# The first layer of a four-layer graph network rebuilt: segment sums by a scan along the sorted edges

## The chip, the cores and the metric

The kernel runs on one core of a Trainium2 chip. The metric is the device time of one execution in microseconds (us). One execution was also recorded by the hardware profiler. The engines in its rows are PE (matrix multiply), PEld (its weight load), DVE (vector), ACT (scalar activations), POOL (here almost only the issuer of indirect DMAs) and SP (issuer of plain DMAs).

## What is computed

There are 50,000 nodes with 128 features and 25,000 edges `(src, dst)`, sorted by `dst`. Four layers follow each other, each with `x = layernorm(x + layer(x))`: a hypergraph convolution, an attention layer, a GIN layer and a SchNet layer. Only the first changes here:

```python
def _hconv(x, W, b, node_idx, edge_idx, hw):        # node_idx = src, edge_idx = dst
    x = x @ W.T
    D = segment_sum(hw[edge_idx], node_idx, num_segments=50000)
    Dinv = where(D > 0, 1.0 / D, 0.0)
    Bdeg = segment_sum(ones_like(edge_idx), edge_idx, num_segments=10000)
    Binv = where(Bdeg > 0, 1.0 / Bdeg, 0.0)
    e = segment_sum(Binv[edge_idx][:, None] * x[node_idx], edge_idx, num_segments=10000)
    out = segment_sum(Dinv[node_idx][:, None] * e[edge_idx], node_idx, num_segments=50000)
    return out + b
h = _hconv(x, W1, b1, node_idx, edge_idx, hw)
mu = h.mean(axis=0); var = h.var(axis=0)
h = gamma * (h - mu) * rsqrt(var + EPS) + beta
h = _hconv(h, W2, b2, node_idx, edge_idx, hw)
x = layernorm(x + h)
```

There are 10,000 hyperedges, but `dst` runs to 49,999. An edge whose `dst` is 10,000 or more adds to no hyperedge (the sum drops it), and when `e[edge_idx]` is read its index is clamped to 9,999. Since `dst` is 50,000 times the square of a uniform number, that is 1 - sqrt(0.2) = 55% of all edges: they all read one and the same row of `e`.

## The kernel before

The edges are padded to 196 tiles of 128 and worked on in 49 groups of U = 4 tiles. A phase (`with Phase(nc, ...)`) owns its buffers and semaphores and ends with a barrier of all engines, so the phases of the list below follow one another without overlap. In a phase each engine runs its own program; `pipelined(eng, last, steps)` interleaves the steps of several groups, a step with lead `n` working `n` groups ahead, and four buffers (`SLOTS`) are in turn. Indirect DMAs (`gather`, L124, and `scatter`, L128) take 128 row numbers from one column of the table `coli`, move 128 rows and are issued by POOL one after the other: one tile is one instruction.

The first layer before, in order, with the phase names as they stand in tensor names:

- `sort`: a bitonic sort on DVE of three words for each of 32,768 places (two orders by `dst`, one by `src`), `words` 128x768. PE turns the array over 14 times.
- `index`: decodes the sorted words, sends the keys through DRAM to fetch each key's neighbours, fills the table `E` (10,000x128) with zeros and writes the hyperedge weights as column 128 of `EW`; ends with 18 column arrays.
- `weights`: small tables for the later layers.
- `e1` (`sum_pass`, L556): for each tile POOL gathers rows of `x` by `src`; DVE compares the tile's keys with each other into a 0/1 matrix (`same`), PE multiplies it by the rows, so that each row holds the sum of its segment within the tile; ACT copies (L544) and stores these to `RAW`. Beside it runs `NodeNorm` for half the nodes (dense rows `x + b2`, layer norm, into `X`).
- `e1fix` (`fix_pass`): mends segments that cross tiles.
- `e1rows` (`hyper_rows`): loads `RAW`, divides by the count, scatters with POOL into `E` (L128). Beside it runs `Filter` (a part of the last layer, dense) for half its 98 groups.
- `e1join`: copies `E` to `EW`, 129 columns wide.
- `n1`, `n1fix`: the same segment sum in the order of `src`, rows of `EW` gathered by hyperedge number; `NodeNorm` for the other half beside it.
- `n1rows` (`node_rows`): divides, multiplies by `W1`, scatters to `X`, and sums for batch norm; `bn` makes scale and shift.
- `e2`, `e2fix`, `e2rows` (affine, other half of `Filter`), `e2join`, `n2`, `n2fix`, `n2rows` (multiply by `W2`, own rows of `x` gathered too, layer norm, scatter to `X`): the second convolution.

The later layers start at 2,978 us of the trace with `dense_1`. The segment sum that a later layer already uses (`Segments`, L2562 before and L2674 after) is a scan on DVE: features on partitions, edges along the row, and a flag row `going` that is 0 where a segment starts.

```python
dve.tensor_tensor_scan(self.sums[:, s], self.going[:, s], values, self.sums[:, before, U * P - 1:U * P],
                       ALU.mult, ALU.add).then_inc(self.summed, 1)
```

In L184 and L185 the sort's two halves of a compare are issued (a minimum, then a maximum), L213 flips signs, and L198 to L205 take the turned array out of PSUM.

Of the kernel before, what the change touches and what calls it, by code (L numbers as in the profile page):

```python
# [130 lines left out]

def sort_phase(nc, T, A):

    with Phase(nc, "sort") as f:
        raw = f.sb("raw", [P, 3, SORT_F], I32)
        keyf = f.sb("keyf", [P, 2, SORT_F])
        offs = f.sb("offs", [P, 2, SORT_F])
        top = f.sb("top", [P, 2, SORT_F], I32)
        words = f.sb("words", [P, 2, 3 * SORT_F])
        signs = f.sb("signs", [P, 8, SORT_F])  # L140
        signs_t = f.sb("signs_t", [P, 7, P])
        ident = f.sb("ident", [P, P])
        turned = f.ps("turned", [P, 2, 512])
        loaded, stage, turn, out = f.sem("loaded"), f.sem("stage"), f.sem("turn"), f.sem("out")
        block = f.block()
        turns = []

        @block.sync
        def _(sp):
            sp.dma_start(raw[:, 0, :], A["dst"]).then_inc(loaded, 16)  # L150
            sp.dma_start(raw[:, 1, :], A["src"]).then_inc(loaded, 16)
            sp.dma_start(raw[:, 2, :], A["edge_no"]).then_inc(loaded, 16)
            sp.dma_start(signs[:], A["sort_signs"]).then_inc(loaded, 16)
            sp.dma_start(signs_t[:], A["sort_signs_t"]).then_inc(loaded, 16)
            sp.dma_start(ident[:], A["ident"]).then_inc(loaded, 16)

        @block.vector
        def _(dve):
            n = 0

            def step(*ins):

                nonlocal n
                for x in ins:
                    x.then_inc(stage, 1)
                n += len(ins)
                dve.wait_ge(stage, n)

            dve.wait_ge(loaded, 96)
            step(dve.tensor_copy(keyf[:], raw[:, 0:2, :]))  # L170
            step(dve.tensor_scalar(offs[:], keyf[:], float(SPLIT), ENC_NEG, ALU.is_lt, ALU.mult))
            step(dve.scalar_tensor_tensor(top[:], keyf[:], ENC_ADD, offs[:], ALU.add, ALU.add))
            w0 = words[:, 0, :].bitcast(I32).rearrange("p (a f) -> p a f", a=3)
            step(*[dve.scalar_tensor_tensor(w0[:, a, :], top[:, k, :], 16, raw[:, pay, :],
                                            ALU.logical_shift_left, ALU.bitwise_or)
                   for a, k, pay in ((0, 0, 2), (1, 0, 1), (2, 1, 0))])
            cur = 0

            def compare(d):

                nonlocal cur
                a = words[:, cur, :].rearrange("p (g t d) -> p g t d", t=2, d=d)
                b = words[:, 1 - cur, :].rearrange("p (g t d) -> p g t d", t=2, d=d)
                step(dve.tensor_tensor(b[:, :, 0, :], a[:, :, 0, :], a[:, :, 1, :], ALU.min),  # L184
                     dve.tensor_tensor(b[:, :, 1, :], a[:, :, 0, :], a[:, :, 1, :], ALU.max))  # L185
                cur = 1 - cur

            turn_no = 0

            def turn_over(mask):  # L190

                nonlocal turn_no, cur
                turns.append((cur, n))
                turn_no += 1
                dve.wait_ge(turn, turn_no)
                new = words[:, 1 - cur, :]
                if mask is None:
                    step(dve.tensor_copy(new[:, 0:512], turned[:, 0, :]),  # L198
                         dve.tensor_copy(new[:, 512:768], turned[:, 1, 0:256]))
                else:  # L200
                    m = mask.unsqueeze(1)
                    step(dve.tensor_tensor(new[:, 0:512].rearrange("p (a q) -> p a q", q=P),
                                           turned[:, 0, :].rearrange("p (a q) -> p a q", q=P),
                                           m.to_broadcast([P, 4, P]), ALU.mult),
                         dve.tensor_tensor(new[:, 512:768].rearrange("p (a q) -> p a q", q=P),  # L205
                                           turned[:, 1, 0:256].rearrange("p (a q) -> p a q", q=P),
                                           m.to_broadcast([P, 2, P]), ALU.mult))
                cur = 1 - cur
# [3045 lines left out]
```

## Time and profile before

| what | value |
|---|---|
| median of 3 runs | 6422.41 us (6422.13 to 6434.59) |
| the profiled execution's own time | 6452.64 us |
| its span | 6450.9 us |
| busy share of the span | POOL 64%, DVE 52%, PE 50%, ACT 37% |
| first layer (start to 2,978 us) | 46% of the span |

The profiled execution was 30.2 us (0.47%) above the median of the runs. A phase appears in the trace as a stretch between two barriers; its busy times by engine are read from a table of windows. An indirect DMA's row on POOL is its issue there, and its packets appear in the queue `q0 software_dynamic`.

### The profile page before, as it was taken

What the parts mean: (1) busy time and instruction counts of PE and PEld (TensorE: products, weight loads), DVE (VectorE), ACT (ScalarE), POOL (GpSimd) and SP (SyncE); (2) the same over time, 40 slices, a digit from 0 to 9 for tenths busy, and PEclk for the clock granted to TensorE, in tenths of its full rate; (3) what the DMA queues carried; (4) which work ended last, traced back from release to release, by engine and by line L of the source; (5) the groups of instructions that cost most, each with busy time, mean ns of one, the idle gap of its engine ahead of it and who ended that gap; (6) DMA issues with size and microseconds to landing.
All of it is one profiled execution on the core that took longest, in us unless ns stands there. A gap on an engine that the chain in (4) does not pass through costs nothing. (4 is left out here: it accounts for less than half of the span.)

```text
span 6450.9 us, 77214 instructions
## 1 busy us (share of the span) xinstructions
PE 3255.0 (50%) x14028; PEld 2402.1 (37%) x14028; DVE 3346.7 (52%) x9118; ACT 2385.2 (37%) x7813; POOL 4137.4 (64%) x4005
## 2 busy tenths in 40 slices
PE   1136712374366133335997655397630244664665
PEld 0134412342344122224775444386630123443332
DVE  7454424442147013335996877676940575554544
ACT  0044313321123002224776888332420254564443
POOL 0175745476757566777732877475777377777777
PEclk9855555586555555557998787698875556776776
DMA  0595459733643794223777777597654594333432
GB/s 12 110 254 158 109 113 192 157 89 96 153 107 99 114 133 89 72 70 112 221 221 181 231 228 224 151 300 216 175 126 107 151 281 137 115 111 115 131 109 86
DMA packets 1414679, 944.74 MB, mean 146 GB/s; under 512 B 169250, under 2 KB 1306846, under 8 KB 1414418
## 3 DMA queue, kind: packets, MB, share of 16 engines
q1 hardware_dynamic: 999346, 568.73, 32.9%
q0 software_dynamic: 130384, 219.36, 15.6%
q10 hardware_dynamic: 284816, 155.37, 8.1%
q14 instruction: 110, 0.90, 0.0%
q8 instruction: 23, 0.38, 0.0%
HBM read 536.67 MB, written 457.15 MB: 154 GB/s over the span
## 5 line engine op out<-in xcount | busy, mean ns | idle before, releaser
L124 POOL DMA_INDIRECT att_got<-X1A,coli x392 | 467.7, 1193 | 323.9 <-DMA att_spare<-in_ident 188.7
L124 POOL DMA_INDIRECT n_sum_v<-EW,coli x392 | 385.8, 984 | 322.2 <-issue 114.2
L534 PE MATMUL n_sum_acc<-n_sum_v,n_sum_same 128*128 128x129 f32 x784 | 198.0, 434 | 605.2 <-DMA n_sum_v<-EW,coli 282.4
L124 POOL DMA_INDIRECT e_sum_v<-in_x,coli x196 | 194.6, 993 | 347.3 <-SPq L485 287.9
L534 PEld LDWEIGHTS n_sum_acc<-n_sum_v,n_sum_same 128*128 128x128 f32 x784 | 172.4, 324 | 630.8 <-issue 446.2
L1866 PE MATMUL att_d_ps_z<-Wzg,att_d_x_t 128*128 128x256 f32 x784 | 280.9, 521 | 227.3 <-ACT att_d_x_t L1876 115.9
L534 PE MATMUL e_sum_acc<-e_sum_v,e_sum_same 128*128 128x129 f32 x784 | 197.3, 436 | 352.4 <-issue 126.3
L534 PEld LDWEIGHTS e_sum_acc<-e_sum_v,e_sum_same 128*128 128x128 f32 x784 | 174.1, 328 | 376.9 <-issue 367.8
L1866 PEld LDWEIGHTS att_d_ps_z<-Wzg,att_d_x_t 128*128 128x128 f32 x784 | 196.4, 263 | 287.5 <-DVE att_d_z L1909 115.0
L124 POOL DMA_INDIRECT coli<-in_src_list,coli x196 | 248.5, 1268 | 68.1 <-issue 62.9
L124 POOL DMA_INDIRECT gat1sum_kept<-F,coli x196 | 203.9, 1040 | 124.7 <-POOLq L88 65.3
L128 POOL DMA_INDIRECT H<-gat1rows_res,coli x196 | 204.1, 1041 | 92.8 <-issue 63.7
L128 POOL DMA_INDIRECT E<-e2rows_mean,coli x196 | 201.4, 1027 | 84.9 <-issue 56.0
L128 POOL DMA_INDIRECT X<-gat_res,coli x196 | 202.6, 1033 | 82.1 <-issue 57.3
L128 POOL DMA_INDIRECT E<-e1rows_mean,coli x196 | 200.0, 1020 | 82.6 <-issue 57.6
L128 POOL DMA_INDIRECT X<-n1rows_res,coli x196 | 204.4, 1043 | 69.1 <-issue 58.2
L128 POOL DMA_INDIRECT X<-gin_res,coli x196 | 204.5, 1043 | 59.7 <-issue 58.8
L124 POOL DMA_INDIRECT e_sum_v<-X,coli x196 | 193.8, 989 | 76.2 <-issue 59.1
L128 POOL DMA_INDIRECT out<-sch_res,coli x196 | 201.5, 1028 | 59.7 <-issue 59.7
L124 POOL DMA_INDIRECT gin_x<-X,coli x196 | 199.6, 1019 | 59.7 <-issue 59.7
L124 POOL DMA_INDIRECT sch_x<-X,coli x196 | 198.9, 1015 | 59.8 <-issue 58.8
L128 POOL DMA_INDIRECT X<-n2rows_res,coli x196 | 195.8, 999 | 59.7 <-issue 59.7
(463 smaller groups left out, 11587.9 us busy)
## 6 DMA issues: line engine op xcount, KB each, us to landing
X1A<-dense_rows SPq DMA_DIRECT2D x98, 272.0 KB
H<-dense_res SPq DMA_DIRECT2D x98, 264.0 KB
RAW<-gat1sum_sums ACTq DMA_DIRECT2D x49, 520.0 KB
gat1rows_rows<-RAW SPq DMA_DIRECT2D x49, 520.0 KB
RAW<-e_sum_sums ACTq DMA_DIRECT2D x98, 258.0 KB
RAW<-n_sum_sums ACTq DMA_DIRECT2D x98, 258.0 KB
e_sum_krow<-keys SPq DMA_DIRECT2D x98, 256.0 KB
n_sum_krow<-keys SPq DMA_DIRECT2D x98, 256.0 KB
```

Of the source, the lines that this page charges most:

```text
L124: return pool.indirect_dma_start(out, None, table, bass.IndirectOffsetOnAxis(ap=index, axis=0))
L128: return pool.indirect_dma_start(table, bass.IndirectOffsetOnAxis(ap=index, axis=0), values, None, bounds_check=rows - 1, oob_is_err=False)
L534: m = pe.matmul(self.acc[s % 2][:, u, 0:self.w], self.same[:, s, u, :], self.v[:, s, u, :], start=True, stop=True)
L1866: t = pe.matmul(self.ps_z[s % 2][:, u, :], self.x_t[:, s, u * P:(u + 1) * P], self.S.Wzg[:], start=True, stop=True)
```

## The change

The table `RAW`, the scatters into `E`, the join and the mending are gone from the first layer. The phases are now:

- `sort` (two words a place: `dst` with the edge number, `dst` with `src`), `index` (decode, neighbours through DRAM; `Ends` finds by two scans and a small matrix product for each place the end of its segment and its length; no zero fills). It also makes three new words a place, with `src` as key.
- `source` (`source_phase`): DVE sorts those three words by `src`, while POOL gathers the 196 tiles of `x` by `src` into one big buffer, `early_x`, on chip.
- `e1` (`edge_stream` with `E`): PE turns `early_x`, DVE scans (`Segments.add_up`), PE turns back, ACT scales by 1/count (`BINV`), SP stores the means densely to `ED`, one row for each place of the order by `dst`. POOL gathers the 196 tiles of hyperedge weights (4 bytes a row). Then DVE sorts a third time (one word), and at the end the sums of the weights are made into `DINV`.
- `n1` (`node_stream`, `NodeNorm` half 0 beside it): POOL gathers `ED` by `EI`, the place of the edge's hyperedge in `ED`; for edges that drop out or clamp `EI` is one place for all. PE turns, DVE scans, PE multiplies by `W1`, ACT scales by `DINV` (L1417), squares (L1424), SP stores densely to `HS`, PE adds up for batch norm.
- `bn`; `e2` (`edge_stream`, `NodeNorm` half 1 beside it): POOL gathers `HS` by `HI`; ACT takes the turned rows with batch norm's scale and shift.
- `n2` (`node_stream`, layer 2): per group POOL issues 4 gathers of `ED`, 4 gathers of own rows of `x`, 4 scatters to `X1`, the gathers 8 groups ahead. `Filter` runs beside it for all 98 groups, two to each of the 49.

From `dense_1` on the two programs differ in names alone. The diff, cut to its core:

```diff
 def build(nc, A, out, upto=None):
...
         sort_phase(nc, T, A)
         index_phase(nc, T, A, S)
+        with ExitStack() as early:
+            E = Early(nc, early)
+            source_phase(nc, T, A, S, E)
+            edge_stream(nc, T, A, S, "e1", E=E)
         weights_phase(nc, A, S)
-        sum_pass(nc, T, S, "e1", 0, A["x"], SRC, C + 1, raw, "ones",
-                 norm=lambda f: NodeNorm(f, S, [A["x"]], S.b0[:], T["X1"], half=0))
-        fix_pass(nc, S, "e1fix", 0, raw, C + 1)
-        hyper_rows(nc, T, A, S, "e1rows", raw, T["E"], affine=False, half=0)
-        join_weights(nc, T, "e1join")
-        sum_pass(nc, T, S, "n1", 1, T["EW"], HYP, C + 1, raw,
-                 norm=lambda f: NodeNorm(f, S, [A["x"]], S.b0[:], T["X1"], half=1))
-        fix_pass(nc, S, "n1fix", 1, raw, C + 1)
-        node_rows(nc, T, A, S, "n1rows", raw, 1)
+        node_stream(nc, T, A, S, "n1", 1, lambda f: NodeNorm(f, S, [A["x"]], S.b0[:], T["X1"], half=0))
         batch_norm(nc, A, S)
-        sum_pass(nc, T, S, "e2", 0, T["X1"], SRC, C + 1, raw, "ones")
-        fix_pass(nc, S, "e2fix", 0, raw, C + 1)
-        hyper_rows(nc, T, A, S, "e2rows", raw, T["E"], affine=True, half=1)
-        join_weights(nc, T, "e2join")
-        sum_pass(nc, T, S, "n2", 1, T["EW"], HYP, C + 1, raw)
-        fix_pass(nc, S, "n2fix", 1, raw, C + 1)
-        node_rows(nc, T, A, S, "n2rows", raw, 2)
+        edge_stream(nc, T, A, S, "e2", norm=lambda f: NodeNorm(f, S, [A["x"]], S.b0[:], T["X1"], half=1))
+        node_stream(nc, T, A, S, "n2", 2, lambda f: Filter(f, T, A, S))
...
+def source_phase(nc, T, A, S, E):
...
+        @block.gpsimd
+        def _(pool):
+            for t in range(EDGE_TILES):
+                gather(pool, E.x[:, t, :], A["x"], S.coli[:, SRC, t:t + 1]).then_inc(picked, 16)
+            pool.wait_ge(picked, 16 * EDGE_TILES)
...
+            half = sorter.vector(dve, step)
...
+def edge_stream(nc, T, A, S, name, E=None, norm=None):
...
+            pipelined(sp, r.iters, [(0, store), (8, load_flags), *(norm.sync_steps(sp) if norm else [])])
...
+            if E:
+                for t in range(EDGE_TILES):
+                    gather(pool, E.hw[:, t:t + 1], A["hw"], S.coli[:, HYP, t:t + 1]).then_inc(picked, 16)
+                pool.wait_ge(picked, 16 * EDGE_TILES)
+            else:
+                r.pool_loop(pool, gathers=(x, T["HS"], HI, x_turned), ahead=0)
...
+            def add_up(i, s):
+                q = i * SLOTS + s
+                dve.wait_ge(x_turned if E else x_ready, done(q))
+                dve.wait_ge(backed, free(q))
+                seg.add_up(dve, i, s, ps_x[s % 2][:] if E else x_t[:, s])
...
+            half = sorter.vector(dve, step)
...
+                for u in range(U):
+                    t = act.activation(res[:, s, u, :], ps_b[s % 2][:, u * P:(u + 1) * P], ACT.Identity,
+                                       scale=S.colf[:, BINV, bass.ds(q * U + u, 1)])
...
+def node_stream(nc, T, A, S, name, layer, beside):
...
+            if first:
+                r.pool_loop(pool, gathers=(x, T["ED"], EI, x_turned))
+                return
...
+            ahead = 8
+            for q in range(-ahead, r.iters):
+                if q >= 0:
+                    r.scatter_group(pool, q, res, T["X1"], SCN, NP_)
+                g = q + ahead
+                if g < r.iters:
+                    r.gather_group(pool, g, x, T["ED"], EI, x_turned)
+                    pool.wait_ge(xb_ready, free(g))
+                    for t in range(g * U, g * U + U):
+                        gather(pool, own[:, g % SLOTS, t % U, :], A["x"], S.coli[:, NOD, t:t + 1]
...
+            run(pe, [(3, multiply), (5, turn), *([(0, count)] if first else [])], beside.tensor_steps(pe))
...
+            run(dve, [(4, add_up)] if first else [
+                (0, lambda i, s: ln.offset(dve, i, s)),
+                (2, add_own),
+                (4, add_up),
```

What POOL issues in the first layer, first before, from the first convolution's sum to the second's scatter (`e_sum_v`, `n_sum_v` are the gathered rows of the sums, `spare` a small DMA that primes a semaphore):

```order
L124 DMA e_sum_v<-in_x,coli 128x128 x196
...
L128 DMA E<-e1rows_mean,coli 10000x128 x196
...
L124 DMA n_sum_v<-EW,coli 128x129 x196
...
L128 DMA X<-n1rows_res,coli 50176x128 x196
...
L124 DMA e_sum_v<-X,coli 128x128 x196
...
L128 DMA E<-e2rows_mean,coli 10000x128 x196
...
L124 DMA n2rows_own<-in_x,coli 128x128 x20
L128 DMA X<-n2rows_res,coli 50176x128 x4
L124 DMA n2rows_own<-in_x,coli 128x128 x4
```

And POOL after, in the same stretch of the program:

```order
L124 DMA early_x<-in_x,coli 128x128 x196
...
L124 DMA early_hw<-in_hw,coli 128x1 x196
...
L124 DMA n_x<-ED,coli 128x128 x196
...
L124 DMA e_x<-HS,coli 128x128 x196
...
L119 DMA n_spare<-in_ident 1x16x1 x4
L124 DMA n_x<-ED,coli 128x128 x4
L124 DMA n_own<-in_x,coli 128x128 x4
...
L128 DMA X<-n_res,coli 50176x128 x4
```

Before, POOL issued nine sets of 196 (a second `n_sum_v` set stands ahead of `n2rows`); now it issues seven, of which the last three are interleaved by fours in one phase.

ACT in the loop of `n1`, one group, before (`n_sum_sums` is the copy of the sums, `n_norm` belongs to `NodeNorm`):

```order
L544 ACTIVATE n_sum_sums<-n_sum_acc 128x516
L546 ISA
L546 DMA RAW<-n_sum_sums 128x4x129
L827 REGISTER_ALU
L828 ACTIVATE n_stdnorm_<-n_mvnorm_,n_epsnorm_ 128x4
L857 ACTIVATE n_norm_res<-n_norm_z,n_shiftnorm_,n_rstdnorm_ 128x128 x4
L775 ISA
L775 DMA X<-n_norm_res 128x4x128
```

And one group of the same loop after (`n_res` are the scaled rows, `n_squares` their squares):

```order
L1417 ISA
L1417 ACTIVATE n_res<-n_ps_o,colf 128x128
L1417 ISA
L1417 ACTIVATE n_res<-n_ps_o,colf 128x128
L1424 ACTIVATE n_squares<-n_res 128x512
L873 ACTIVATE n_stdnorm_<-n_mvnorm_,n_epsnorm_ 128x4
L902 ACTIVATE n_norm_res<-n_norm_z,n_shiftnorm_,n_rstdnorm_ 128x128 x4
L820 ISA
L820 DMA X<-n_norm_res 128x4x128
```

The pair at L1417 stands four times in a group (two are shown). The one wide copy and its store give way to four scaled rows and a square; the store is now on SP's queue.

## Rows read from the trace of the kernel before

**Rows 1.** The page's busy times: us, share of the span, instructions.

```profile
PE 3255.0 (50%) x14028; PEld 2402.1 (37%) x14028; DVE 3346.7 (52%) x9118; ACT 2385.2 (37%) x7813; POOL 4137.4 (64%) x4005
```

**Rows 2.** Windows over the first layer's phases (start:end, length, then as labelled).

```profile
core 0: us, PE busy (x) PEld busy (x) DVE busy (x) ACT busy (x) POOL busy (x), PEclk, DMA share, GB/s
0.00:188.00 188.00, 21.59 (x84) 15.99 (x84) 147.87 (x282) 0.00 (x0) 0.21 (x4) 1.00 0.04 13
188.00:259.00 71.00, 6.50 (x28) 5.70 (x28) 21.07 (x52) 0.00 (x0) 0.00 (x0) 1.00 0.64 99
259.00:288.00 29.00, 3.88 (x14) 3.21 (x14) 11.46 (x53) 3.27 (x5) 0.00 (x0) 0.54 0.19 50
288.00:553.00 265.00, 100.89 (x392) 87.60 (x392) 142.78 (x588) 120.80 (x295) 194.63 (x196) 0.51 0.91 243
553.00:561.00 8.00, 2.04 (x8) 1.69 (x8) 0.48 (x2) 0.17 (x1) 0.00 (x0) 0.50 0.15 38
561.00:850.00 289.00, 190.59 (x490) 116.42 (x490) 120.89 (x295) 90.57 (x246) 202.03 (x200) 0.50 0.38 101
850.00:898.00 48.00, 0.00 (x0) 0.00 (x0) 0.00 (x0) 0.00 (x0) 0.00 (x0) 0.50 0.59 107
898.00:1250.00 352.00, 101.78 (x392) 87.84 (x392) 143.06 (x589) 120.82 (x295) 192.21 (x196) 0.50 0.96 183
...
1258.00:1543.00 285.00, 192.53 (x788) 118.20 (x788) 117.61 (x345) 61.07 (x100) 206.43 (x200) 0.85 0.29 82
1543.00:1550.00 7.00, 0.00 (x0) 0.00 (x0) 5.45 (x12) 0.40 (x1) 0.00 (x0) 0.50 0.10 29
...
2155.00:2457.00 302.00, 96.21 (x392) 84.56 (x392) 33.94 (x49) 29.45 (x49) 193.57 (x196) 0.52 0.93 130
...
2466.00:2978.00 512.00, 152.03 (x588) 119.30 (x588) 183.54 (x836) 120.55 (x296) 387.11 (x396) 0.51 0.25 71
```

**Rows 3.** POOL's lines from 0 to 2,978 us: busy, mean ns, idle before.

```profile
L124 POOL DMA_INDIRECT n_sum_v<-EW,coli x392 | 385.8, 984 | 322.2 <-issue 114.2 <-PE n_sum_acc L534 104.0 <-SPq L485 104.0
L128 POOL DMA_INDIRECT X<-n2rows_res,coli x196 | 195.8, 999 | 59.7 <-issue 59.7
L124 POOL DMA_INDIRECT n2rows_own<-in_x,coli x196 | 189.2, 966 | 59.9 <-issue 58.8 <-SPq L718 0.5 <-DVE n2rows_z L1218 0.3
```

**Rows 4.** DVE's lines by form in the sort, 12 to 186 us.

```profile
L184 DVE TENSOR_TENSOR sort_words<-sort_words 128x384 f32<-128x384 f32 x120 | 67.0, 558 | 4.1
L213 DVE TENSOR_TENSOR sort_words<-sort_words,sort_signs 128x768 f32<-128x768 f32 x8 | 7.7, 958 | 0.3
L202 DVE TENSOR_TENSOR sort_words<-sort_turned,sort_signs_t 128x512 f32<-128x512 f32 x7 | 4.8, 692 | 11.9 <-PE sort_turned L232 11.9
L199 DVE COPY sort_words<-sort_turned 128x256 f32<-128x256 f32 x7 | 2.9, 414 | 0.0
```

**Rows 5.** DMA queues in the sum of `e1`, 288 to 542 us: packets, MB, share of 16 engines.

```profile
q0 software_dynamic: 6214, 12.75, 20.3%
```

**Rows 6.** The same in the sum of `n1`, 898 to 1247 us.

```profile
q0 software_dynamic: 6272, 12.96, 42.5%
```

**Rows 7.** The same in the sum of `n2`, 2155 to 2442 us.

```profile
q0 software_dynamic: 6086, 12.61, 58.6%
```

**Rows 8.** The same in the attention's gathers of 544-byte rows, 3476 to 3960 us.

```profile
q0 software_dynamic: 9824, 21.40, 14.8%
```

**Rows 9.** Timeline in `dense_1` of the second layer: start us, us, instruction.

```profile
3105.31 1.23 DVE L1769 SCALAR_TENSOR_TENSOR dense_elu<-dense_grown,dense_pos 128x1024 f32<-128x1024 f32 x1 [0.24 <-ACT dense_grown L1730]
3105.42 1.93 POOL L124 DMA_INDIRECT coli<-in_src_list,coli  x1 [0.31 <-issue]
```

**Rows 10.** The tile `dense_elu`: ns min/median/max of its 98 writes.

```profile
L1769 DVE SCALAR_TENSOR_TENSOR dense_elu<-dense_grown,dense_pos x98: 1224/1226/1227, 2993.0 to 3464.9; 128x1024 f32<-128x1024 f32 x98
```

**Rows 11.** DVE's scan in the GIN layer, 5385 to 5920 us.

```profile
L2587 DVE TENSOR_TENSOR_SCAN gin_seg_sums<-gin_seg_going,gin_seg_sums,gin_v_t 128x512 f32<-128x512 f32 x49 | 62.9, 1283 | 31.8 <-ACT gin_v_t L2705 31.0
```

**Rows 12.** ACT's lines in `e1`, 288 to 553 us.

```profile
L857 ACT ACTIVATE e_norm_res<-e_norm_z,e_shiftnorm_,e_rstdnorm_ 128x128 f32<-128x128 f32 x196 | 80.0, 478 | 0.5 <-ACT e_sum_sums L544 0.5
L544 ACT ACTIVATE e_sum_sums<-e_sum_acc 128x516 f32<-128x516 f32 x49 | 29.4, 601 | 104.9 <-PE e_sum_acc L534 101.5 <-ACT e_norm_res L857 3.4
```

**Rows 13.** Timeline in `index`: DVE waits for the neighbours' keys.

```profile
241.90 0.69 DVE L359 TENSOR_TENSOR index_new<-index_key,index_prv 128x512 f32<-128x512 f32 x1 [45.26 <-DMA index_nxt<-keys]
```

More of the change, by code:

```diff
@@ L177, in _ @@
[L177 to L208, printed above, removed]
@@ L240, in _ @@
+            act.dma_start(T["sorted"], sorter.words[:, marks["half"], :]).then_inc(out, 16)
             act.wait_ge(out, 16)
@@ L439, in _ @@
-            sp.wait_ge(kept, 16 * 10)
-            with nc.allow_non_contiguous_dma(reason="a column of the table"):
-                sp.dma_start(T["EW"][:, C:C + 1], A["hw"]).then_inc(filled, 16)
-            sp.wait_ge(filled, (fills + 1) * 16)
-            for o in range(2):
-                sp.dma_start(prv[:, o, :], T["keys"][o, 0:SORT_N].rearrange("(p f) -> p f", p=P)
-                             ).then_inc(back, 16)
-                sp.dma_start(nxt[:, o, :], T["keys"][o, 2:SORT_N + 2].rearrange("(p f) -> p f", p=P)
-                             ).then_inc(back, 16)
@@ new lines, in _ @@
+            sp.wait_ge(stage, marks["key"])
+            neighbours(nc, sp, T, 0, key[:], guard, prv[:], nxt[:], kept, back)
+            with nc.allow_non_contiguous_dma(reason="two keys per partition"):
+                for h in range(2):
+                    sp.dma_start(T["last"][0].rearrange("(p h) -> p h", h=2)[:, h:h + 1],
+                                 key[:, h * P + P - 1:h * P + P]).then_inc(kept, 16)
+            sp.wait_ge(kept, 80)
+            sp.dma_start(last_row[:], T["last"][0:1, 0:EDGE_TILES].to_broadcast([HALF_T, EDGE_TILES])
+                         ).then_inc(tile_keys, 16)
@@ L550, in steps_of @@
[L550 to L567 removed]
+            sp.wait_ge(stage, marks["words"])
@@ L1152, in _ @@
             sp.dma_start(w[:], A[f"L0_W{layer}T"]).then_inc(r.weights, 16)
-            sp.dma_start(bias[:], A["L0_b2_rows"]).then_inc(r.weights, 16)
-            sp.wait_ge(r.weights, 32)
-            r.prime(sp, (masked, inverted, scaled, turned, turned_out, product, flag_set, squared, counted,
-                         *(ln.sems if ln else ())))
-            r.load(sp, [(rows, groups_of(raw))])
+            if not first:
+                sp.dma_start(bias[:], A["L0_b2_rows"]).then_inc(r.weights, 16)
@@ L1315, in _ @@
-            if layer == 1:
-                act.wait_ge(counted, r.iters + SLOTS)
-                act.activation(S.affine_sums[:, 0, :], ps_sum[:], ACT.Copy).then_inc(summed, 1)
-                act.activation(S.affine_sums[:, 1, :], ps_sq[:], ACT.Copy).then_inc(summed, 1)
+                act.wait_ge(r.ready, done(q))
+                act.activation(squares[:, s], res[:, s], ACT.Square).then_inc(squared, 1)
+            run(act, [(2, rows), (1, square)] if first else [
+                (1, lambda i, s: ln.by_logarithm(act, i, s)),
+                (0, lambda i, s: ln.scale(act, i, s, z, res, r.ready, r)),
+            ], beside.scalar_steps(act))
```

1120 lines of the change are left out of this document (602 added, 518 removed).

## The prediction

> **What bounds the kernel now.** The busy times of the page come first: POOL is the busiest engine with 64% [rows 1]. An average over four layers says little of one layer, so the windows of the first layer come next [rows 2]. They show three kinds of phase. In the gathers of `e1` and in the row phases (265, 289, 285, 512 us) POOL has 194 to 206 us of busy time for each 196 to 200 indirect DMAs. The POOL lines add the gap: 0.97 to 1.0 us busy and 59.7/196 = 0.30 of "issue" each, so 1.27 to 1.30 us from one indirect DMA to the next [rows 3]. 196 of these are 249 to 255 us, which is the length of such a phase less its start and end; `n2rows` has two sets and lasts 512. In the sums of `n1` and `n2` (352, 302 us) POOL has the same 193 us, but waits, and the DMA share is 0.96 and 0.93 [rows 2]: the DMA engines are the bound there. The third kind is pure latency: fix 8, join 48, `bn` 7, and `index` 71, of which DVE waited 45.3 us for the neighbours' keys, with only small DMAs and the zero fills of `E` in the queues [rows 2, 13].
>
> Why are the gathers of `n1` slow? A packet of q0 takes 0.203 x 16 x 254 / 6214 = 0.13 us of a DMA engine in `e1`, 0.425 x 16 x 349 / 6272 = 0.38 in `n1` and 0.586 x 16 x 287 / 6086 = 0.44 in `n2`, with 2.05 KB in each [rows 5 to 7]. It is not the odd row of 516 bytes: rows of 544 bytes take 0.148 x 16 x 484 / 9824 = 0.12 [rows 8]. What `n1` and `n2` alone have is that 55% of their edges read one row. The gathers by themselves fill 0.425 x 349 = 148 us of all engines in `n1`, the rest 0.535 x 349 = 187.
>
> **The change, part by part** (us; the new first layer against 2,978).
>
> Sort, two words: 144. The old sort took 174 for three words from 12 to 186. Of it 8 flips are 7.7 and 14 turns 14 x (0.69 + 0.41 + 1.7 of waiting for PE) = 39, so a pair of compares is (174 - 8 - 39)/120 = 1.06 [rows 4]. For two words a compare has 256 elements; a DVE operation of that size took 0.41 [rows 4], so I take 0.79 a pair. 120 x 0.79 + 8 x 0.7 + 14 x 2.0 = 129; start and end of the old phase (188 - 174 = 14) are kept.
>
> Index: 39. 71 less the wait of 45.3 leaves 26. The round trip of two small DMAs comes back without the fills ahead of it: `fix` does load, product and store in 8 [rows 2], so some 5; `Ends` and the new words are about 20 DVE operations of 0.3 to 0.4, so 8.
>
> Source: 279. POOL's 196 gathers stand against DVE's three-word sort (174, as before, plus decode and `Ends`, some 30, so 205). Undisturbed POOL needs 196 x 1.28 = 251 plus 4 and is the longer. But the sort is the one place where DVE operations with two SBUF inputs run back to back beside POOL. In `dense_1` an indirect DMA that started 0.11 after such an operation lasted 1.93 instead of 0.94, just beyond its end [rows 9]. The DVE operations did not grow: 1224 to 1227 ns in all 98 [rows 10]. So I charge POOL the rest of the running operation, about half of 0.55, here 0.2 to 0.25 for each gather: 118 gathers in 174, and 78 x 1.28 = 100 behind, so 274 plus 5. The bounds are 255 (no charge) and 300 (a full operation each time).
>
> The Trainium skill ("SBUF — State Buffer", section "SBUF: two separate sides") says that DVE and GpSimd share a port pair as an exclusive lock, taken by whichever starts first and held for its whole instruction, the other blocked, for a DVE operation with two SBUF inputs against a GpSimd one that reads SBUF. The row agrees where DVE was first; the constant 1224 to 1227 ns shows nothing of the other direction.
>
> `e1`: 270. POOL's 196 gathers of 4-byte weights at 1.28 are 251, with 8 of start and end; the stream (PE, one scan of 1.28 a group [rows 11], ACT four scaled rows of 0.48 as in [rows 12], one store) needs about 2.1 a group, 105 in all, and the one-word sort 120 x 0.54 + 8 x 0.41 + 14 x 1.55 = 90: 195 on DVE, hidden behind POOL. `DINV` needs all weights, so its tail of some 20 operations and four trips to PE lies behind: 10. If POOL's cover were gone, 205 to 215 would stand here.
>
> Weights 29 and `bn` 6, as before.
>
> `n1`: 348. Other engines per group (7.2 at 348): PE 192.5/49 = 3.9 of rows work less the division's turn, ACT 120.8/49 = 2.5 for `NodeNorm` and copy [rows 2, 12] less 0.6 plus four rows of 0.48 and a square of 0.6, so 4.4, to 4.8 with waits between; DVE 143/49 = 2.9 and a scan of 1.28, so 4.2 at most. All lie below POOL's 5.1. The DMA work stays: key rows give way to flag rows of the same 256 KB, the raw store (258 KB) to `HS` (256 KB), `NodeNorm` is the same, and `EI` still sends 55% of the edges to one row. So the DMA bound of 187 + 148 = 335 stays, and the phase with it, less the 129th column. The lower bound is POOL's, 263.
>
> `e2`: 269, the 265 of `e1` before (196 gathers, `NodeNorm` beside, DMA at 0.91) plus 4 for ACT's work in the chain: 4.75 a group against POOL's 5.1.
>
> `n2`: 767. 588 indirect DMAs at 1.29 = 759, and 8 for start and end. Nothing else is near 15.5 a group: PE 3.1 from `n2rows` (152/49) and 2 x 3.9 for two `Filter` groups (190.6/49 [rows 2], which included none of the sum) = 10.9 at most; DVE 183.5/49 = 3.7 and 2 x 2.5 = 8.7; ACT 2.5 and 2 x 1.85 = 6.2. DMA: 168 for the hot gathers (0.586 x 287 [rows 7]), 0.25 x 512 = 128 for `n2rows`, and 2 x 110 for `Filter`: 516 of 767. The gathers are eight groups ahead, 15.4 x 8 = 123 us of cover.
>
> Gone: four fixes (32), two joins (88), two sets of 196 scatters into `E`, and 32 us of `index`.
>
> Sum: 144 + 39 + 279 + 270 + 29 + 348 + 6 + 269 + 767 = 2151, 827 less than 2978. Everything from `dense_1` on is the same. Span 6450.9 - 827 = 5624, the profiled execution's own time 5626. That one was 30 above the median of the runs, so the median should be near 5600. Why the two differed I can't read; it is an offset carried over.
>
> **The rivals.**
>
> A. POOL's rate in `n1` (time 5515). If the cost of a packet in the old `n1` did not come from the one hot row but from the table `EW` or its rows, `n1` falls to 263: 85 less. For it: `n2` was slower by the packet than `n1` with less traffic, which a hot row alone does not explain. Against: the 544-byte rows at 0.12 [rows 8].
>
> B. DVE waits for POOL too (time 5720). If each indirect DMA also holds up the compares for its 0.95, `source` is no longer a maximum but nearly a sum: 196 x 0.95 = 186 on top of 205, less what still overlaps, so about 395, 120 more; `e1` would gain 20 at most, since its DVE side of 195 has 55 of slack. This is the lock of the Trainium skill's section read in both directions. Against: [rows 10], though one operation of 98 per stretch is thin evidence beside 240 of them back to back.
>
> C. A stream that waits (time 5700). Each group now passes PE, DVE, PE and ACT in turn; if one of these chains can't be kept four groups deep, `n1`, `e2` or `n2` run slower than POOL by 1 us a group: 49 each, 50 to 150 in all. PE at its lower clock (0.50 in most of these windows [rows 2]) makes this likelier in `n2`.
>
> D. Slower than before (time over 6435). In `n2` POOL, PE and DVE would have to follow one another: 15.4 + 10.9 + 8.7 = 35 a group, 1715 instead of 767, more than the 827 gained: 6540. It decides from 767 + 827 = 1594 on, 32.5 a group. The buffers in between make it very unlikely.
>
> **How the numbers follow.** The forecast case 5600 has 0.45 (5560 to 5650 on its own, from the bounds of `source` and 10 to 20 on `index`, `e1` and `sort`). A has 0.20, B 0.19, C 0.145, D 0.015. B and C may also add up, which the upper end holds in part. The range 5480 to 5740 leaves out about 2 in 10: A with `source` undisturbed below, C at its upper end or B with C above. The measurement of this kernel can tell about 0.2%, 13 us, from no change; only D or a case near it comes out there or slower: faster 0.98, same 0.005, slower 0.015.
>
> **What the changed profile would show.** The windows by phase: nine lengths against the nine terms. In `source`: POOL's mean above 1.1 us during the sort and 0.97 behind it, the sort's L184 unchanged at 558 (B would show its gaps grown and a sort of more than 250). In `e1`: DVE done before POOL. In `n1`: q0's packet price at 0.38 and a DMA share above 0.9 (A: 0.13, and POOL's idle time all "issue"). In `n2`: POOL busy 76% with "issue" the one reason for its gaps (C: waits for `x_turned` or `res`). What would make the prediction wrong most: the price of the hot row, the two-input operations beside POOL, and an `index` phase whose many small steps I counted but the trace of before doesn't show.

## The result and the profile after

The changed kernel takes 5597.55 us (5589.73 to 5611.2, 4 runs) against 6424.84 (6422.13 to 6434.59): a ratio of 0.871, 95% interval 0.869 to 0.873, or 827 us less. The forecast was 5600. That closeness is luck in part, for two misses cancel: the phases came to 28 us less than forecast, and the offset of 30 us that I subtracted belonged to one execution (see `b_again`). The windows by phase show the first part. They stand for sort, index, source, e1, weights, n1, bn, e2 and n2, in the columns of [rows 2].

```profile
core 0: us, PE busy (x) PEld busy (x) DVE busy (x) ACT busy (x) POOL busy (x), PEclk, DMA share, GB/s
0.00:142.00 142.00, 15.63 (x56) 10.03 (x56) 108.29 (x267) 0.00 (x0) 0.20 (x4) 1.00 0.05 16
142.00:182.00 40.00, 6.36 (x26) 5.42 (x26) 22.55 (x66) 0.00 (x0) 0.00 (x0) 1.00 0.20 52
182.00:458.00 276.00, 25.25 (x98) 18.71 (x98) 159.09 (x309) 0.00 (x0) 202.50 (x196) 1.00 0.21 57
458.00:718.00 260.00, 81.88 (x428) 64.38 (x428) 138.86 (x327) 56.99 (x197) 186.10 (x196) 0.63 0.36 106
718.00:747.00 29.00, 3.89 (x14) 3.21 (x14) 11.88 (x54) 1.98 (x4) 0.00 (x0) 0.50 0.19 50
747.00:1055.00 308.00, 242.11 (x1374) 238.04 (x1374) 170.43 (x590) 167.68 (x492) 187.45 (x196) 0.63 0.95 209
1055.00:1062.00 7.00, 0.00 (x0) 0.00 (x0) 1.66 (x11) 0.29 (x1) 0.00 (x0) 0.50 0.03 0
1062.00:1351.00 289.00, 97.99 (x392) 75.03 (x392) 167.20 (x590) 177.80 (x490) 206.12 (x196) 0.50 0.81 222
1351.00:2123.00 772.00, 481.59 (x1568) 343.55 (x1568) 346.92 (x1131) 285.32 (x786) 575.92 (x592) 0.54 0.38 97
```

| phase | forecast | measured |
|---|---|---|
| sort | 144 | 142 |
| index | 39 | 40 |
| source | 279 | 276 |
| e1 | 270 | 260 |
| weights | 29 | 29 |
| n1 | 348 | 308 |
| bn | 6 | 7 |
| e2 | 269 | 289 |
| n2 | 767 | 772 |
| sum | 2151 | 2123 |

Seven of nine are within 10 us. Two are not: `n1` is 40 shorter, `e2` 20 longer. From `dense_1` on, the span has 3473 us here (5596.3 less 2123.5) and had 3472 before (6450.9 less 2978.7): the gain lies in the first layer alone.

POOL's lines in three places tell most of the story. First `source` while DVE sorts (182 to 364 us) and after it (366 to 450), then `n1`, then `e2` (columns as in [rows 3]).

```profile
L124 POOL DMA_INDIRECT early_x<-in_x,coli x130 | 138.9, 1069 | 224.6 <-ACTq L86 182.1 <-issue 42.4
L124 POOL DMA_INDIRECT early_x<-in_x,coli x65 | 62.4, 959 | 19.8 <-issue 19.8
L124 POOL DMA_INDIRECT n_x<-ED,coli x196 | 187.5, 956 | 126.0 <-issue 53.3 <-SPq L763 40.2 <-PE n_ps_x L1338 32.5
L124 POOL DMA_INDIRECT e_x<-HS,coli x196 | 206.1, 1052 | 101.7 <-issue 55.5 <-SPq L763 42.3 <-PE e_ps_x L1190 4.0
```

A gather beside the sort lasts 1069 ns, behind it 959. In `n1` POOL waits 32.5 us for PE to free its buffers, and behind PE stand transfers: PE waits for gathered rows, ACT for the stores of `HS` (747 to 1050 us).

```profile
L1338 PE MATMUL n_ps_x<-identity,n_x 128*128 128x128 f32 x196 | 46.2, 382 | 25.9 <-DMA n_x<-ED,coli 24.2 <-DVE n_seg_sums L2699 1.7
L1417 ACT ACTIVATE n_res<-n_ps_o,colf 128x128 f32<-128x128 f32 x196 | 55.9, 368 | 144.4 <-DMA HS<-n_res 74.8 <-PE n_ps_o L1346 52.2 <-ACT n_norm_res L902 9.8
```

In `e2` POOL hardly waits, but each of its gathers lasts 1052 ns. The "SPq" and "ACTq" terms are the time since the phase before. The queue of the gathers in `n1`, 747 to 1050 us, beside [rows 6]:

```profile
q0 software_dynamic: 6272, 12.86, 36.4%
```

A packet takes 0.364 x 16 x 303 / 6272 = 0.28 us of a DMA engine, not the 0.38 that I carried over.

### The profile page after: what moved, and what is told of

Read it like the earlier page. It is cut to its first block and busy times, and to the rows that moved or that the text cites. A ratio compares the mean times of both kernels' runs of the same rounds, so it can differ in the third digit from the quotient of the medians.

```text
span 5596.3 us, 73887 instructions
## 1 busy us (share of the span) xinstructions
PE 3064.5 (55%) x13902; PEld 2320.4 (41%) x13902; DVE 3326.8 (59%) x8911; ACT 2407.9 (43%) x8201; POOL 3721.5 (66%) x3601
## 5 line engine op out<-in xcount | busy, mean ns | idle before, releaser
L124 POOL DMA_INDIRECT n_x<-ED,coli x392 | 381.7, 974 | 185.7 <-issue 113.0
L124 POOL DMA_INDIRECT early_x<-in_x,coli x196 | 202.5, 1033 | 244.7 <-ACTq L86 182.1
L124 POOL DMA_INDIRECT e_x<-HS,coli x196 | 206.1, 1052 | 101.7 <-issue 55.5
L1054 DVE TENSOR_SCALAR n_flt_cut<-n_flt_ps,n_flt_be 128x256 f32<-128x256 f32 x98 | 47.4, 484 | 378.8 <-PE n_flt_ps L988 378.8
L128 POOL DMA_INDIRECT X<-gat_res,coli x196 | 200.0, 1020 | 83.0 <-issue 56.7
L1338 PE MATMUL n_ps_x<-identity,n_x 128*128 128x128 f32 x392 | 97.9, 398 | 268.1 <-DMA n_x<-ED,coli 263.4
L128 POOL DMA_INDIRECT X<-n_res,coli x196 | 193.0, 985 | 67.3 <-issue 58.5
L124 POOL DMA_INDIRECT early_hw<-in_hw,coli x196 | 186.1, 949 | 73.2 <-issue 62.6
L124 POOL DMA_INDIRECT att_got<-H,coli x196 | 185.0, 944 | 70.2 <-issue 57.6
L124 POOL DMA_INDIRECT n_own<-in_x,coli x196 | 186.6, 952 | 59.7 <-issue 59.1
L1822 PE MATMUL dense_ps_o<-W2x,dense_elu 128*128 128x132 f32 x1568 | 202.3, 283 | 1.5 <-DVE dense_res L1890 1.5
```

The source lines that it names most:

```text
L124: return pool.indirect_dma_start(out, None, table, bass.IndirectOffsetOnAxis(ap=index, axis=0))
L128: return pool.indirect_dma_start(table, bass.IndirectOffsetOnAxis(ap=index, axis=0), values, None, bounds_check=rows - 1, oob_is_err=False)
L1054: dve.tensor_scalar(self.cut1[:, s], self.ps_1[s % 2][:, 0:n], self.be1[:, 0:1], CAP, ALU.add, ALU.min).then_inc(self.cut1_ready, 1)
L1338: t = pe.transpose(ps_x[:, u * P:(u + 1) * P], x[:, s, u, :], S.ident[:])
L1822: t = pe.matmul(ps_o[:, u, 0:H2W], elu[:, s, c, u * P:(u + 1) * P], S.W2x[:, c, :], start=(c == 0), stop=(c == 1))
```

## The experiments

Twelve kernels ran. The first five ask about `n1`, `n2` and the shared row. A "packet" below is the mean over all packets of q0, as above; half of them have 4 bytes and take 9 ns each, the others have 4096 (4128 in the kernel before).

**a_spread**: no shared row, in the changed kernel.

```diff
-            step(dve.scalar_tensor_tensor(tmp[:], ends.back[:], none[:, 3:4], hyper[:], ALU.add, ALU.mult))
-            step(dve.tensor_scalar(ei[:], tmp[:], none[:, 2:3], None, ALU.add),
+            step(dve.tensor_tensor(tmp[:], ends.back[:], ends.flat[:], ALU.subtract))
+            step(dve.tensor_tensor(tmp[:], tmp[:], hyper[:], ALU.mult))
+            step(dve.scalar_tensor_tensor(ei[:], tmp[:], -1.0, ends.flat[:], ALU.add, ALU.add),
```

> The changed kernel, but an edge whose dst is 10,000 or more reads the row of ED at its own place instead of the one shared row; its output therefore differs from the reference in those edges' terms. One more vector operation in index, all else the same. Theory 1 (the shared row is what makes the gathers of n1 dear): the packets of q0 in n1 fall from 0.28 us of a DMA engine by the queue's share to about 0.13 as for the rows of x, 40 to 50 us of all 16 engines less, and n1 falls from 308 to 260 to 268, POOL's rate; n2 stays at 773 because POOL sets it. Rival (the price is the queueing of packets at a DMA share of 0.95, whatever they read): the packet stays above 0.24 and n1 at 300 or more.

Measured: 5565.2 us. `n1` has 273 us; the window 747 to 1020 and its q0 row:

```profile
747.00:1020.00 273.00, 237.02 (x1374) 233.36 (x1374) 168.37 (x592) 169.73 (x491) 188.95 (x196) 0.64 0.86 235
q0 software_dynamic: 6272, 12.86, 18.0%
```

A packet is 0.13 us, and 35 us of the phase are gone, so the shared row is worth 35 us in `n1` after the change. `n1` stopped at 273, not 260 to 268: POOL's 196 gathers end at 996 us, and a drain of 24 follows. `n2` stayed at 772, as POOL's rate says.

**b_spread**: the same question to the kernel before.

```diff
-                 dve.tensor_scalar(arr[:, 9, :], bits[:, 2, 1, :], float(N_HYPER - 1), None, ALU.min),
+                 dve.tensor_scalar(arr[:, 9, :], bits[:, 2, 1, :], 0.199, float(N_HYPER - 1), ALU.mult, ALU.min),
```

> The kernel before, but the hyperedge number that is gathered in n1 and n2 is 0.199 times dst instead of dst clamped to 9,999, so that no row is shared by 55% of the edges; the output differs from the reference. Theory 1 (shared row): n1's sum falls from 352 to 265 to 310 and n2's from 302 to 258 to 265, the packets of q0 from 0.38 and 0.44 to 0.13 to 0.20. Theory 2 (rows of 516 bytes at a pitch of 516 bytes are the dear part): both lengths stay within 15 us of 352 and 302.

Measured: 6324.6 us against 6429.5, ratio 0.984 (0.981 to 0.987). From the first gather of `n1` to the mending's product it took 354.1 us in [rows 2]'s trace and takes 270.1 here (896.3 to 1166.4); in `n2` the same stretch took 298.8 and takes 262.7. Its q0 row, 896 to 1155 us:

```profile
q0 software_dynamic: 6272, 12.96, 20.8%
```

**b_pitch**: rows of 512 bytes, the shared row kept.

```diff
-        sum_pass(nc, T, S, "n1", 1, T["EW"], HYP, C + 1, raw,
+        sum_pass(nc, T, S, "n1", 1, T["E"], HYP, C + 1, raw, "ones",
...
-        sum_pass(nc, T, S, "n2", 1, T["EW"], HYP, C + 1, raw)
+        sum_pass(nc, T, S, "n2", 1, T["E"], HYP, C + 1, raw, "ones")
```

> The kernel before, but n1 and n2 gather rows of E (512 bytes at a pitch of 512) instead of EW (516 bytes at 516), with a column of ones for the weights, as e1 does; the shared row stays. The hyperedge weights are thereby left out. Theory 1 alone (shared row): n1 and n2 stay within 10 us of 352 and 302. Theory 2 (the odd pitch makes a shared row dearer): n1 falls to about the 308 of the changed kernel and n2 by 20 or more, the packets of q0 in n1 from 0.38 to about 0.28.

**b_again**: the kernel before, unchanged.

> The kernel before, unchanged, for a second profile of it. The first one's execution was 28 us above the median of its runs. Theory (the time of the phases with the shared row varies from one execution to the next): the second profile is within 15 us of the median, and what it has less lies in the sums of n1 and n2, 352 and 302 in the first. Rival: profiled executions of this kernel are always some 30 us longer, and the phases are as before.

These two are read together. `b_pitch` takes 6418.4 us, ratio 0.9985 (0.997 to 1.000); `b_again` 6425.3, its profiled execution 6429.2. The same stretch of `n1` takes 343.1 us in `b_pitch` and 344.0 in `b_again`, that of `n2` 290.0 and 290.6. The q0 rows of their `n1` (889 to 1230 and 895 to 1238 us):

```profile
q0 software_dynamic: 6272, 12.86, 39.3%
```

```profile
q0 software_dynamic: 6272, 12.96, 41.7%
```

So neither the odd pitch nor the table `EW` shows in the length of the two phases (a packet in `n1` is 0.34 us in `b_pitch` and 0.36 in `b_again`), and Rival A's cause falls. Of the 7 us by which the first layer of `b_pitch` is shorter than that of `b_again`, under 2 lie in these two sums. Against the first profile alone `b_pitch` would have looked 11 us faster in `n1`; the second profile of the unchanged kernel shows that 10 of these are the difference between two executions. It also explains most of the offset. The first layer ended at 2978.7 us in the first profile and at 2954.4 in the second. Of these 24 us, 10 are in the sum of `n1` and 8 in that of `n2`: in these two executions it is mainly the phases with the shared row that differ.

**a_noown**: 392 indirect DMAs in `n2` instead of 588.

```diff
-                    pool.wait_ge(xb_ready, free(g))
-                    for t in range(g * U, g * U + U):
-                        gather(pool, own[:, g % SLOTS, t % U, :], A["x"], S.coli[:, NOD, t:t + 1]
-                               ).then_inc(own_in[g % SLOTS], 16)
...
+                sp.wait_ge(xb_ready, free(q))
+                sp.dma_start(own[:, s], groups_of(A["x"])[q]).then_inc(own_in[s], 16)
```

> The changed kernel, but in n2 the own rows of x come by one plain load of consecutive rows a group instead of four indirect gathers; the wrong rows are added, so the output differs. It takes 196 of the 588 indirect DMAs from POOL in n2. If POOL alone sets n2 (my prediction): 392 x 1.29 + 14 = 520, from 773. Rival (PE with Filter beside it, 481.6 us busy in 783 at a clock of 0.54, is close behind): n2 stops at 560 to 640 and POOL's idle time is put down to others than issue.

Measured: 5482.3 us, `n2` 642. The window, and POOL's longest wait there (in total, times, longest):

```profile
1364.00:2006.00 642.00, 456.58 (x1568) 327.12 (x1568) 347.38 (x1131) 285.16 (x786) 395.34 (x396) 0.60 0.45 116
POOL X L128 <- ACT n_res L902: 126.6, 45, 11.6
```

and in the changed kernel, 1351 to 2115 us:

```profile
POOL n_x L124 <- issue: 59.7, 196, 0.3
POOL n_own L124 <- issue: 59.1, 194, 0.3
POOL X L128 <- ACT n_res L902: 8.8, 4, 4.6
```

POOL sets `n2` after the change, waiting for other engines 9 us in the loop. But the next limit is near: 642/49 = 13.1 a group, through the chain that ends in ACT's `n_res`, with `Filter` beside it, though PE is busy for only 9.3 of these. Which member of the chain sets these 13.1 was not tested. My sentence that nothing else is near 15.5 took PE's busy time (10.9) for its pace.

The next four ask about POOL, DVE and what is hidden.

**a_serial**: source's gathers behind the sort.

```diff
+            pool.wait_ge(stage, marks["key"])
             for t in range(EDGE_TILES):
                 gather(pool, E.x[:, t, :], A["x"], S.coli[:, SRC, t:t + 1]).then_inc(picked, 16)
```

> The changed kernel, but in source POOL starts its 196 gathers only when the sort and the decoding are done. Theory (an indirect DMA waits for the rest of a running DVE operation with two SBUF inputs, the sort never waits for POOL): the compares last the 558 and 551 ns and the sort the 174 to 175 us that they have with gathers beside; all but a few gathers last 0.944 us; source takes 178 + 196 x 1.245 + 8 = about 430 instead of 275. Rival (the lock works in both directions, DVE pays too): the sort alone is shorter than with gathers beside, by 10 us or more.

Measured: 5775.6 us, `source` 442 us. The gathers, and the sort's compares (ns min/median/max, first and last start):

```profile
L124 POOL DMA_INDIRECT early_x<-in_x,coli x196 | 186.2, 950 | 428.1 <-DVE source_key L225 365.6 <-issue 62.4
L157 DVE TENSOR_TENSOR source_words<-source_words x120: 557/558/560, 190.1 to 362.1; 128x384 f32<-128x384 f32 x120
```

and the compares of the changed kernel, with gathers beside them:

```profile
L157 DVE TENSOR_TENSOR source_words<-source_words x120: 557/559/619, 190.8 to 364.1; 128x384 f32<-128x384 f32 x120
```

Alone, the compares span 172.0 us; with 130 gathers beside them 173.3. The sort pays 1.3 us in all, the gathers pay 196 x (1.033 - 0.950) = 16 (1.033 is the mean of all 196 in `source`). Rival B is out. The Trainium skill ("SBUF — State Buffer", section "SBUF: two separate sides") has the lock held for the whole instruction by whichever starts first: the longer gathers agree with it in direction where DVE is first; the other direction is nearly absent from these rows, at 1.3 us for 130 gathers, and there the measurement decides.

**a_nohw**: what POOL covers in `e1`.

```diff
-                for t in range(EDGE_TILES):
+                for t in range(4):
...
-            dve.wait_ge(picked, 16 * EDGE_TILES)
+            dve.wait_ge(picked, 64)
+            step(dve.memset(E.hw[:, 4:EDGE_TILES], 1.0))
```

> The changed kernel, but in e1 POOL gathers the hyperedge weights of 4 tiles only, the others are set to 1 on DVE; the output differs. It uncovers what lies hidden behind POOL in e1. By the wait of 54.5 us that DVE has for the weights in the changed kernel, e1 falls from 261 to about 261 - 54 = 207 (stream and sort one after the other, then the tail). If the packets or POOL had slowed DVE's sort beside them, it falls to below 200.

Measured: 5540.1 us; `e1` is 199 us:

```profile
457.00:656.00 199.00, 75.85 (x428) 59.50 (x428) 138.51 (x328) 57.13 (x197) 3.79 (x4) 0.67 0.44 137
```

So 61 us of `e1` are POOL's alone; stream, sort and tail fit in 199, near the 205 to 215 of my sum, and were hidden as said.

**a_xt_psum**: the input of the scan in `e2` moved from SBUF to PSUM.

```diff
-            x_t = f.sb("x_t", [P, SLOTS, U * P])
+            x_t = f.ps("x_t", [P, SLOTS, U * P])
```

> The changed kernel, but in e2 ACT writes the turned rows (x_t) to PSUM instead of SBUF, so that the scan of 1.28 us a group has one input in SBUF and one in PSUM, as in e1 and n1. Nothing else changes, and the output is the same. Theory (POOL's indirect DMAs wait for DVE operations with two SBUF inputs, and the scan is the longest of them): POOL's mean in e2 falls from 1.052 to about 0.96 as in n1, 196 x 0.09 = 18 us, and e2 from 288 to 268 to 275; the kernel gets 12 to 20 us faster than the changed one, 5578 to 5586 at the same clock. Rival (e2 is slow for DMA, share 0.82, or for ACT's chain): e2 stays within 5 us.

Measured: 5581.7 us (5565.2 to 5591.6, 5 runs), ratio 0.868 (0.867 to 0.869) to the kernel before. POOL's line, and the window:

```profile
L124 POOL DMA_INDIRECT e_x<-HS,coli x196 | 190.3, 971 | 101.7 <-issue 58.5 <-SPq L763 42.3 <-PE e_ps_x L1190 0.9
1062.00:1335.50 273.50, 100.68 (x392) 73.81 (x392) 167.36 (x590) 177.61 (x490) 190.28 (x196) 0.50 0.86 235
```

The gather falls from 1052 to 971 ns, 196 x 0.081 = 16, and `e2` by 15.5. The scan itself lasts the same 1.28 us. So the place of one input buffer was what made these gathers 81 ns longer.

**a_early_norm**: half of `NodeNorm` beside `e1` instead of `n1`.

```diff
-            edge_stream(nc, T, A, S, "e1", E=E)
-        weights_phase(nc, A, S)
+            weights_phase(nc, A, S)
+            edge_stream(nc, T, A, S, "e1", E=E,
+                        norm=lambda f: NodeNorm(f, S, [A["x"]], S.b0[:], T["X1"], half=0))
...
-        node_stream(nc, T, A, S, "n1", 1, lambda f: NodeNorm(f, S, [A["x"]], S.b0[:], T["X1"], half=0))
+        node_stream(nc, T, A, S, "n1", 1, lambda f: Nothing())
```

> The changed kernel, but the first half of NodeNorm runs beside e1 instead of n1, with the weights phase ahead of e1; the output is the same. If DMA bandwidth sets n1 and POOL comes next: n1 falls from 308 to 258 to 265. e1's stream then has NodeNorm's DVE work of 2.9 us a group before the sort: 49 x 4.2 = 206 for the stream at least and 90 for the sort and 10 behind it, so e1 grows from 261 to 310 to 325. The sum is a draw, between -5 and +20 us. If ACT's wait for the stores of HS (74.8 us in n1) or the PE chain were the limit and not the DMA share, n1 stays above 290.

Measured: 5596.8 us (ratio 0.870, 0.868 to 0.871), a draw:

```profile
486.00:780.00 294.00, 106.31 (x428) 81.42 (x428) 243.15 (x868) 142.54 (x442) 188.68 (x196) 0.51 0.63 181
780.00:1054.00 274.00, 230.52 (x1370) 226.48 (x1370) 63.38 (x52) 81.39 (x245) 185.38 (x196) 0.67 0.74 141
```

The q0 row of `n1`, 780 to 1053 us:

```profile
q0 software_dynamic: 6272, 12.86, 39.4%
```

`n1` falls by 34 with the shared row in place, `e1` grows by 34 (less than the 49 I gave it at least). A packet still takes 0.394 x 16 x 273 / 6272 = 0.27 us, as dear as with `NodeNorm` beside it, but the DMA engines have less other work. So `n1`'s excess over 273 needs both, the row and the traffic beside it: take away either and POOL's rate and the drain are left.

The last three move the shared row and copy it; the output is kept.

**c_rows1, c_rows2, c_best**: the index of the copies (128 in `c_best`, 1 and 2 in the others), and the copying; `c_best` also has the edit of `a_xt_psum`.

```diff
+        "copies": (EP + 1 + j % P).astype(np.float32),
...
+            step(dve.tensor_tensor(tmp[:], ends.back[:], copies[:], ALU.subtract),
+                 dve.tensor_copy(S.hot[:], none[:, 2:3]))
+            step(dve.tensor_tensor(tmp[:], tmp[:], hyper[:], ALU.mult))
+            step(dve.scalar_tensor_tensor(ei[:], tmp[:], -1.0, copies[:], ALU.add, ALU.add),
...
+            gather(pool, v[:], T["ED"], S.hot[:]).then_inc(got, 16)
...
+            sp.dma_start(T["ED"][EP:EP + P, :], v[:]).then_inc(put, 16)
```

> The changed kernel with the shared row moved: after e1 and after e2 a small phase (one gather of 128 equal rows, one store) copies the row that the edges with dst of 10,000 or more share behind ED's 25,088 rows, and these edges read the copy at row 25,088; the output is the same. One copy here, so it is still one shared row at another address. Theory (one row that 13,800 gathers share is served one read after the other): n1 stays within 10 us of 308. If the address of the row decides its price (before, n1 took 352 with the row in another table): n1 moves by more than 10 us. The two small phases cost 7 to 12 us each.

> The same with two neighbouring copies of the shared row, edges taking turns. Theory (each row is served one read after the other, about 20 ns each by 287 us for 13,800 reads in n2 before): two rows halve it, the packet falls from 554 ns to 250 to 350 and n1 from 308 to 275 to 285. Rival (what is dear is a place in memory wider than a row, a bank or page): two neighbours are as dear as one, n1 stays at 300 or more.

> The changed kernel with 128 copies of the shared row and with e2's turned rows in PSUM (the edit of a_xt_psum); the output is the same. n1 falls to the 273 of a_spread (35 less), e2 to 273 (15 less), the two small phases cost 7 to 12 us each: 25 to 35 us faster than the changed kernel, 5562 to 5572 us. If all 128 copies lie where one is dear, n1 stays above 295 and the kernel at 5585 or more.

Measured: 5629.4, 5596.4 and 5585.8 us (5577.0 to 5592.2; ratio 0.869, 0.868 to 0.870). `n1` with `bn` takes 316.4, 280.2 and 283.5 us, where the changed kernel takes 315.4 and `a_spread` 280.7 (from the first memset of `n1` to that of `e2`). A packet of q0 takes 0.27, 0.12 and 0.12 us in the three. The rows of `c_rows1`, 760 to 1080 us, and of `c_rows2`, 760 to 1040 us, and the window of `n1` in `c_best`:

```profile
q0 software_dynamic: 6356, 13.05, 33.5%
q0 software_dynamic: 6274, 12.86, 16.8%
753.00:1029.00 276.00, 235.33 (x1370) 231.89 (x1371) 168.01 (x591) 169.82 (x491) 189.03 (x196) 0.64 0.83 233
```

This other address changes nothing; two neighbouring copies take away the whole excess. What is dear is one row, not a wider place in memory. Of the 4096-byte packets alone the mean is 554 ns in the changed kernel, and I had expected two copies to halve that (250 to 350 ns); it is 231, no more than the 242 of `a_spread`. So reads served strictly one after the other for each row, my theory there, give too high a number for two copies, and how a shared row costs time stays open.

The size of the excess is less sharp than its cause. Four more profiles have an `n1` that the edit did not touch: from memset to memset it takes 315.0 us in `a_xt_psum`, 318.9 in `a_nohw`, 321.4 in `a_serial` and 327.1 in `a_noown`. Over the 280.7 of `a_spread` that is 34 to 46 us; without the sharing three kernels lie between 280.2 and 283.5.

The two small phases cost some 7 us each. In the first layer `c_best` is 35 us shorter than the changed kernel (2088.4 against 2123.5), as expected, but its whole span only 21, and its 5585.8 misses the 5562 to 5572 that I gave it. From `dense_1` on it takes 3487 us instead of 3473. The first attention phase has 20 more (and the others a few less), counted from its first gather to the next phase's first copy: 704 us (2590.4 to 3294.8) instead of 685 (2626.9 to 3311.6). Its instructions are the same and as long; what differs is the queue that loads code, first `c_best`, 2590 to 3294 us, then the changed kernel, 2626 to 3310:

```profile
q14 instruction: 65, 0.53, 0.3%
```

```profile
q14 instruction: 14, 0.11, 0.1%
```

All three kernels with copies have 65 packets there; the changed kernel, `a_spread`, `a_xt_psum` and `a_early_norm` have 14 or 15. That the code's new place in memory makes a loop reload fits, but no run tested it. The two small phases and these later phases are also what puts `c_rows1`, where nothing is gained, behind the changed kernel. By the medians the fastest kernel that keeps the output is therefore `a_xt_psum`, 16 us (0.3%) ahead of the changed one; the intervals of the two ratios just touch (0.867 to 0.869, 0.869 to 0.873), and the 15.5 us in `e2` are the better evidence. `c_best` can't be told from either by its interval (0.868 to 0.870).

## Why the prediction was right, and where it was not

**The bound and the direction.** Seven sets of 196 indirect DMAs instead of nine, and no joins and fixes: borne out. From one to the next they take 1.27 us in `e1`, 1.30 in `n2`, 1.35 in `source` and 1.36 in `e2`. POOL sets `source`, `e1`, `e2` and `n2` (`a_serial`, `a_nohw`, `a_xt_psum`, `a_noown`), and `sort` and `index` were sized right from rows of other shapes. `source` came out within 3 us by two errors that nearly cancel: the charge for each gather beside the sort was twice too high (below), so that the last gather ended 265 us after the first began and not 274, and the end of the phase took 10 us and not 5.

**`n1`, 40 too long.** The step that failed is "the DMA bound of 187 + 148 = 335 stays". Of the two terms the 187 held: 0.594 x 303 = 180 after. The 148 did not: 0.364 x 303 = 110. The two still add up, to 290 of 303 us: what was wrong is that 148 was carried over from another loop. The cause that I named, the shared row, is shown (`a_spread`, `b_spread`, `c_rows2`), but its price differs from loop to loop: 0.12 to 0.14 us a packet without sharing or with copies, 0.27 to 0.28 in the new `n1`, with `NodeNorm` beside it or not, 0.36 and 0.38 in the two profiles of the old one, 0.44 in the old `n2`. The sharing cost 74 to 84 us in the old `n1` and costs 35 now (34 to 46 over all profiles). Why the same 55% of reads cost less in the new loop stays open: pitch (`b_pitch`) and address (`c_rows1`) are excluded.

PE was sized too low in the same phase: 3.9 us a group forecast, 242/49 = 4.9 measured, close to POOL's 5.1. It was not the limit, since POOL waits 0.3 us for PE in `a_spread` at the same PE work.

**`e2`, 20 too short.** "plus 4 for ACT's work in the chain" was the wrong place to look. I applied the wait of [rows 9] to the sort, where it was worth 0.11 us a gather and not 0.2 to 0.25, and left it out of `e2`, where the scan reads `x_t` from SBUF and is the longest DVE operation of the group: 16 us. The second miss is the drain. The gathers of the old `e1`, from which I took 265, and those of `e2` (ns min/median/max, first and last start):

```profile
L124 POOL DMA_INDIRECT e_sum_v<-in_x,coli x196: 940/945/1447, 288.4 to 541.5; - x196
L124 POOL DMA_INDIRECT e_x<-HS,coli x196: 939/944/1938, 1062.6 to 1327.2; - x196
```

From the first gather to the last it takes 264.6 us instead of 253.1, and from the last to the end of the phase 24 instead of 11.5. So of the 24 us over the old 265, for which the forecast had 4, 11.5 are longer gathers (1.052 us against 0.993; alone they take 0.950 in `a_serial`) and 12.5 the drain. That the drain is longer because a group now passes PE, ACT, DVE, PE and ACT is my reading of it; no run tested it.

**`e1`, 10 too long.** The gathers of 4-byte rows went at 0.949 + 0.32 = 1.27 and their last ended with 11 us of tail, of which 2 wait for the data and 9 are the 14 steps behind it; I had counted start and end twice.

**The offset.** "It is an offset carried over" was wrong: `b_again` ran 6429 in its profile. By it the first layer fell from 2954 to 2123, 831 us, which agrees with 827 between the medians. My 827 was made against the slower trace; with the phases as measured the sum gives 5598, and nothing was to be subtracted.

**Three slips in the working.** The terms of `sort` give 143, not 144. B's 395 is more than the 186 + 205 = 391 that it is made of. And the gather of [rows 9] ended 0.8 us after the DVE operation, not just beyond its end; it was 0.99 longer than 0.94. None of them changes a verdict.

**The rivals.** A's number (85 us off `n1`) was half reached, its cause was not there (`b_pitch`). B is excluded by 1.3 us. C (a waiting stream) holds for neither `n1` nor `n2`: with the row spread, `n1` has POOL's rate; but with POOL's load cut in `n2` (`a_noown`) a chain like C's stands at 13.1 us a group. D was far: `n2` is at 15.8 us a group against the 32.5 that it needed.

## What to carry to other kernels

When a gather's index is clamped or padded, count how often one row is read: here 55% of the reads on one row cost 105 us in the old kernel and 35 in the new one. Two copies of it were enough, but making them and what moved elsewhere cost as much as they gave (`c_rows2` takes 5596.4 us, the changed kernel 5597.6). Where a queue of indirect DMAs sets the pace, try one input of the longest vector operation beside it in PSUM: one word of a declaration gave back 16 us. And profile a kernel twice before its own time is used as an offset: the phases that vary show themselves.

## What the runs showed of the hardware that was not expected

- An indirect DMA beside back-to-back DVE compares with two SBUF inputs grew from 0.950 to 1.069 us on average, the compares by 1.3 us in 173.
- Two neighbouring copies of a shared row brought the 4096-byte packet from 554 ns in the mean to 231.
- The same gathers with the row shared took 554 ns a packet in one loop and 720 and 748 in another (two executions, 4128 bytes), for a reason that no run found.
- Two executions of one program differ by 10 us in one phase with a shared row (354.1 and 344.0); a phase without an edit took 315 to 327 us in five profiles.
- A change in the first layer moved a later, unchanged phase by 20 us, with 65 code-loading packets in place of 14.
